# A graph layer's row fetch: a third tile of every second block fetched by row loads instead of a gather

## The diff under test

In the even blocks from 2 to 24 the gather of tile 1 is left out, 12 gathers in all. Its 128 rows are loaded one by one into a buffer of their own, half of them during each of the two blocks before: 40 a block on SyncE's queue, which now loads 168 rows a block, and 24 on ScalarE's, which now loads 152. SyncE loads 21 rows behind each edge load instead of 16, and ScalarE five or four behind each seed instead of four. SyncE reads 24 row addresses at a time into registers instead of 32; ScalarE still reads 16. The first multiplication of these blocks is split in two, and its second half waits for the rows of the new buffer.

```diff
-    SPLOAD, ACTLOAD = 32, 16
+    SPLOAD, ACTLOAD = 24, 16
+    SPN, ACTN = P + 40, P + 24
...
-        row_at = nc.dram_tensor("row_at", (NBLK + 2, 2 * P), I32, kind="Internal").ap()
+        row_at = nc.dram_tensor("row_at", (NBLK + 2, SPN + ACTN), I32, kind="Internal").ap()
...
-        row_calc = pair_rows[0:NBLK + 2, 0, :].bitcast(I32)
-        sp_idx = x_ring[0:1, 2, 2, :].bitcast(I32).rearrange("a (z p) -> a z p", z=2)
-        act_idx = x_ring[0:1, 1, 3, :].bitcast(I32).rearrange("a (z p) -> a z p", z=2)
+        third_rows = x_ring[:, 0, 2, :]
+        row_calc = pair_rows[0:NBLK + 2, :, :].rearrange("p t d -> p (t d)").bitcast(I32)[:, 0:SPN + ACTN]
+        sp_idx = [x_ring[0:1, 2, 2 + z, :].bitcast(I32)[:, 0:SPN] for z in range(2)]
+        act_idx = [x_ring[0:1, 1 - z, 3, :].bitcast(I32)[:, 0:ACTN] for z in range(2)]
...
             def load_sp_indices(b, z):
-                sp.dma_start(sp_idx[:, z, :], row_at[bass.ds(b, 1), 0:P]).then_inc(sp_idx_loaded[z], 16)
+                sp.dma_start(sp_idx[z], row_at[bass.ds(b, 1), 0:SPN]).then_inc(sp_idx_loaded[z], 16)
 
             held = [None]
 
-            def fetch_rows(z, first, rows=16):
+            def fetch_rows(z, first, rows=SPN // 8):
                 for n in range(first, first + rows):
                     if n % SPLOAD == 0:
                         held[0] = nc.values_load_multi_w_load_instructions(
-                            sp_idx[0:1, z, n:n + SPLOAD], engines=[nc.sync.engine], min_val=0, max_val=(N - 1) * ROW,
+                            sp_idx[z][0:1, n:n + SPLOAD], engines=[nc.sync.engine], min_val=0, max_val=(N - 1) * ROW,
                             skip_runtime_bounds_check_because="src holds row numbers of x")[1]
-                    sp.dma_start(row_pair[z][n:n + 1, 0, :].bitcast(U8), row_in_table(held[0][n % SPLOAD])
-                                 ).then_inc(sp_landed[z], 16)
+                    if n < P:
+                        sp.dma_start(row_pair[z][n:n + 1, 0, :].bitcast(U8), row_in_table(held[0][n % SPLOAD])
+                                     ).then_inc(sp_landed[z], 16)
+                    else:
+                        q = n - P + (0 if z else 64)
+                        sp.dma_start(third_rows[q:q + 1, :].bitcast(U8), row_in_table(held[0][n % SPLOAD])
+                                     ).then_inc(sp_third, 16)
 
             def edge_block(b, z, turns):
                 static = isinstance(b, int)
@@ -324,8 +334,11 @@
                         if (c, s) == (0, 1) and not (static and b < 2):
                             sp.wait_ge(out_ready, b - 1)
                             sp.dma_start(x_res, rows_of(x, 2 * b - 4, 2)).then_inc(x_res_loaded, 16)
+                        if (c, s) == (2, 0) and z == 0 and not (static and b == 0):
+                            sp.wait_ge(msg_ready, 32 * b + 1)
+                            sp.sem_inc(third_free, 1)
                         if not (static and b == NBLK - 1):
-                            fetch_rows(1 - z, 32 * c + 16 * s)
+                            fetch_rows(1 - z, (2 * c + s) * (SPN // 8))
             sp.wait_ge(row_at_stored, 16)
             load_sp_indices(1, 1)
             load_sp_indices(2, 0)
...
-            def gather(b, c, s, tiles=TPG):
+            def gather(b, c, s, tiles=TPG, third=False):
                 i = 4 * b + c
                 for j in range(tiles):
                     if j % 4 == 0:
                         if not (isinstance(i, int) and i == 0):
                             pool.wait_ge(msg_ready, 8 * i + 4 * s + 2 * (j // 4) - 6)
                         pool.sem_inc(gather_turn, 1)
+                    if third and j == 1:
+                        continue
                     pool.indirect_dma_start(out=gathered[:, s, j, :], out_offset=None, in_=node_table,
                                             in_offset=bass.IndirectOffsetOnAxis(ap=src_stage[:, c, 8 * s + j:8 * s + j + 1],
                                                                                 axis=0)
                                             ).then_inc(rows_landed[s][j // 4], 16)
 
-            def gather_block(b):
+            def gather_block(b, third):
                 for c in range(4):
                     pool.wait_ge(idx_staged, 4 * b + c + 1)
-                    gather(b, c, 0, 6 if c == 1 and not (isinstance(b, int) and b == 0) else 8)
+                    gather(b, c, 0, 6 if c == 1 and not (isinstance(b, int) and b == 0) else 8, c == 0 and third)
                     gather(b, c, 1, 6 if c == 3 else 8)
-            gather_block(0)
-            with pool.Fori(1, NBLK) as b:
-                gather_block(b)
+            gather_block(0, False)
+            gather_block(1, False)
+            with pool.Fori(1, NBLK // 2) as q:
+                gather_block(2 * q, True)
+                gather_block(2 * q + 1, False)
+            gather_block(NBLK - 1, True)
...
             def load_act_indices(b, z):
-                act.dma_start(act_idx[:, z, :], row_at[bass.ds(b, 1), P:2 * P]).then_inc(act_idx_loaded[z], 16)
+                act.dma_start(act_idx[z], row_at[bass.ds(b, 1), SPN:SPN + ACTN]).then_inc(act_idx_loaded[z], 16)
 
             held = [None]
 
-            def fetch_rows(z, first, rows=4):
+            def fetch_rows(z, first, rows):
                 for n in range(first, first + rows):
                     if n % ACTLOAD == 0:
                         held[0] = nc.values_load_multi_w_load_instructions(
-                            act_idx[0:1, z, n:n + ACTLOAD], engines=[nc.scalar.engine], min_val=0, max_val=(N - 1) * ROW,
+                            act_idx[z][0:1, n:min(n + ACTLOAD, ACTN)], engines=[nc.scalar.engine], min_val=0, max_val=(N - 1) * ROW,
                             skip_runtime_bounds_check_because="src holds row numbers of x")[1]
-                    act.dma_start(row_pair[z][n:n + 1, 1, :].bitcast(U8), row_in_table(held[0][n % ACTLOAD])
-                                  ).then_inc(act_landed[z], 16)
+                    if n < P:
+                        act.dma_start(row_pair[z][n:n + 1, 1, :].bitcast(U8), row_in_table(held[0][n % ACTLOAD])
+                                      ).then_inc(act_landed[z], 16)
+                    else:
+                        q = n - P + 40 + (0 if z else 64)
+                        act.dma_start(third_rows[q:q + 1, :].bitcast(U8), row_in_table(held[0][n % ACTLOAD])
+                                      ).then_inc(act_third, 16)
 
             def seed_block(b, z, turns):
                 done = not (isinstance(b, int) and b < 2)
@@ -519,7 +542,7 @@
                     for j in range(8):
                         seed(4 * b + c, j)
                         if not last:
-                            fetch_rows(1 - z, 32 * c + 4 * j)
+                            fetch_rows(1 - z, 38 * c + 19 * (j // 4) + 5 * (j % 4), 5 if j % 4 < 3 else 4)
...
-            def landed(b, c, s, h):
+            def landed(b, c, s, h, first_quads):
                 if h == 0:
-                    return 64 * (4 * b + c + 1)
+                    return first_quads + 64 * c + 64 if s == 0 else 64 * (4 * b + c + 1)
...
-            def multiply(b, c, u, r, turn):
+            def multiply(b, c, u, r, first_quads, turn, third_turn):
                 i = 4 * b + c
                 m = 8 * i + 2 * u + r
                 s, h, q = u // 2, u % 2, 2 * (u % 2) + r
                 if r == 0:
-                    dve.wait_ge(rows_landed[s][h], landed(b, c, s, h))
+                    dve.wait_ge(rows_landed[s][h], landed(b, c, s, h, first_quads))
...
                 dve.wait_ge(edge_mm, m + 1)
-                nc.vector.tensor_tensor(msg[:, q, :, :], ps_E[q][:], rows, ALU.mult).then_inc(msg_ready, 1)
+                if (c, u, r) == (0, 0, 0) and third_turn is not None:
+                    nc.vector.tensor_tensor(msg[:, q, 0, :], ps_E[q][:, 0, :], gathered[:, s, 2 * q, :], ALU.mult)
+                    dve.wait_ge(sp_third, 16 * 80 * third_turn)
+                    dve.wait_ge(act_third, 16 * 48 * third_turn)
+                    nc.vector.tensor_tensor(msg[:, q, 1, :], ps_E[q][:, 1, :], third_rows, ALU.mult).then_inc(msg_ready, 1)
+                else:
+                    nc.vector.tensor_tensor(msg[:, q, :, :], ps_E[q][:], rows, ALU.mult).then_inc(msg_ready, 1)
...
                 dve.wait_ge(node_stored[z], 16 * stores_in(z))
-            edge_block(0)
+            edge_block(0, 0)
             nc.vector.sem_inc(out_ready, 1)
             dve.wait_ge(idx_loaded, 32)
-            edge_block(1, (1, 1))
-            edge_block(2, (0, 1))
+            edge_block(1, 256, (1, 1))
+            edge_block(2, 496, (0, 1), 1)
             with dve.Fori(0, (NBLK - 3) // 2) as p:
-                edge_block(2 * p + 3, (1, p + 2))
-                edge_block(2 * p + 4, (0, p + 2))
+                edge_block(2 * p + 3, 496 * p + 752, (1, p + 2))
+                edge_block(2 * p + 4, 496 * p + 992, (0, p + 2), p + 2)
```

(21 more changed lines are left out.)

## The program it belongs to

```python
def reference(x, src, dst, edge_attr_128, L0_gnn_W_node, L0_gnn_b_node, L0_gnn_W_edge, L0_gnn_b_edge, L0_gnn_W_out, L0_gnn_b_out):
    # inside: node_features = h, edge_features = edge_attr_128, edge_indices = [src, dst]
    h = jnp.maximum(_layernorm(x, axis=-1), 0.0)           # x: 6250 x 256
    node_t = h @ W_node + b_node                           # 6250 x 256
    edge_t = edge_attr_128 @ W_edge + b_edge               # 206250 x 128 -> 206250 x 256
    messages = node_t[src] * edge_t
    aggregated = jax.ops.segment_sum(messages, dst, num_segments=6250)   # dst is sorted
    return x + aggregated @ W_out + b_out
```

## The kernel as it stood

| | us |
|---|---|
| median of 3 runs (1989.48 to 1994.09) | 1990.32 |
| the profiled execution, its own time | 1985.72 |
| the profiled execution, its span | 1983.9 |
| busy in the span: TensorE matmuls | 1725.9 (87%) |
| busy: GpSimd | 1485.1 (75%) |
| busy: VectorE | 952.6 (48%) |
| busy: ScalarE | 584.7 (29%) |

### Its profile

How to read it: one execution, slowest core, us unless ns; L and a number is a source line. 1 busy time by engine, 2 the same in 40 slices (tenths; PEclk the granted TensorE clock), 3 DMA queues, 4 the chain that set the end, 5 groups by cost and what they waited for, 6 DMA issues and landing times.

```text
span 1983.9 us, 48515 instructions
## 1 busy us (share of the span) xinstructions
PE 1725.9 (87%) x10471; PEld 1537.8 (78%) x10471; DVE 952.6 (48%) x2109; ACT 584.7 (29%) x1027; POOL 1485.1 (75%) x1573
## 2 busy tenths in 40 slices
PE   8779888889888888898888898888888988988987
PEld 6668777778777787787777787887777877877876
DVE  6454444445444445445444444444444444444444
ACT  6523223223233232232232232232232232232231
POOL 7677777777777777777777777777777777777775
PEclk9889999998999999998998998999999998999998
DMA  9755556555555655655555555555555555555554
GB/s 307 246 155 175 167 162 183 173 163 183 173 163 172 184 163 172 183 164 172 175 171 172 174 170 174 173 164 181 171 164 173 173 172 173 172 174 172 161 181 128
DMA packets 138066, 348.59 MB, mean 176 GB/s; under 512 B 36231, under 2 KB 57049, under 8 KB 137817
## 3 DMA queue, kind: packets, MB, share of 16 engines
q0 software_dynamic: 75072, 205.10, 35.3%
q1 hardware_dynamic: 50022, 131.88, 20.4%
q10 hardware_dynamic: 12722, 9.46, 1.6%
HBM read 333.45 MB, written 12.85 MB: 175 GB/s over the span
## 4 chain that ended last, share of the span: by engine, by line
POOL 32%; issue 24%; DMA 18%; PE 12%; DVE 6%; DVEq 3%; ACTq 2%; SPq 1%; ACT 1%; POOLq 0%
POOL gathered L385 32%; DMA gathered<-node_table,src_stage 16%; PE ps_A L952 6%; PE ps_E L938 4%; DVE msg L714 4%; ACTq L508 2%; DMA x_ring<-in_x 1%; DVEq L718 1%; PE ps_E L912 1%; SPq L310 0%; DVE stat L582 0%; DMA x_ring<-row_at 0%; DVE aggT L723 0%; ACT ps_E L468 0%; PE ps_B L979 0%
## 5 line engine op out<-in xcount | busy, mean ns | idle before, releaser
L385 POOL DMA_INDIRECT gathered<-node_table,src_stage x1510 | 1432.0, 948 | 467.0 <-issue 430.4
L952 PEld LDWEIGHTS ps_A<-sel,msg 128*128 128x128 f32 x6440 | 884.2, 202 | 349.2 <-DVE msg L714 184.9
L952 PE MATMUL ps_A<-sel,msg 128*128 128x80 f32 x6440 | 886.0, 284 | 235.7 <-DVE msg L714 234.3
L938 PE MATMUL ps_E<-we_sb,e_sb 128*128 128x256 f32 x3224 | 913.8, 408 | 3.8 <-DMA e_sb<-in_edge 2.1
L468 ACT COPY ps_E<-bias 128x512 f32<-128x512 f32 x802 | 472.4, 589 | 1256.5 <-DVE msg L714 970.0
L714 DVE TENSOR_TENSOR msg<-ps_E,gathered 128x512 f32<-128x512 f32 x755 | 518.3, 687 | 598.0 <-DMA gathered<-node_table,src_stage 542.6
L938 PEld LDWEIGHTS ps_E<-we_sb,e_sb 128*128 128x128 f32 x3224 | 587.8, 202 | 57.5 <-ACT ps_E L468 2.9
L723 DVE TENSOR_TENSOR aggT<-aggT,ps_A 128x160 f32 x403 | 129.6, 322 | 278.6 <-PE ps_A L952 206.0
L682 DVE TENSOR_TENSOR sel<-ps_I,rel 128x320 f32<-128x320 f32 x403 | 193.8, 481 | 48.4 <-issue 44.9
L372 POOL DMA_INDIRECT raw<-in_x,src_early x50 | 47.5, 950 | 15.3 <-issue 14.9
L727 DVE COPY src_stage<-src_all 128x16 int32 (+1 forms) x100 | 18.2, 182 | 65.4 <-ACT aT_sb L490 65.4
(11 more groups left out here) (72 smaller groups left out, 270.8 us busy)
## 6 DMA issues: line engine op xcount, KB each, us to landing
e_sb<-in_edge SPq DMA_DIRECT2D x202, 512.0 KB
pair_rows<-node_table SPq DMA_DIRECT2D x1536, 1.0 KB
pair_rows<-node_table ACTq DMA_DIRECT2D x1536, 1.0 KB
x_ring<-node_table SPq DMA_DIRECT2D x1536, 1.0 KB
x_ring<-node_table ACTq DMA_DIRECT2D x1536, 1.0 KB
gathered<-node_table,src_stage POOLq DMA_INDIRECT x1514, 2.9
x_ring<-in_x SPq DMA_DIRECT2D x12, 512.0 KB, 6.3
node_table<-msg SPq DMA_DIRECT2D x24, 256.0 KB, 5.1
```

The source lines that it names most:

```text
L385: pool.indirect_dma_start(out=gathered[:, s, j, :], out_offset=None, in_=node_table, in_offset=bass.IndirectOffsetOnAxis(ap=src_stage[:, c ...
L938: last = nc.tensor.matmul(ps_E[j % 4][0:TE, t, :], e_sb[:, (j // 4) % 2, c * TE:(c + 1) * TE], we_sb[:], start=False, stop=True, skip_grou ...
L952: last = nc.tensor.matmul(ps_A[u % 2][:, h, 0:WIN], msg[0:TE, j % 4, t, h * P:(h + 1) * P], sel[0:TE, u % 2, 2 * r + t, :], start=(r == 0 ...
```

## A guess before measuring

The prediction took GpSimd's issue of the gathers to bound the kernel: 12 gathers at 1.25 us save 15.0 us, less 3 us for late seeds and edge loads, so 12 us, giving 1978 us, range 1971 to 2000 us.

## Timing with the edit

New time over old: 1.0458, so slower.

| | before | after |
|---|---|---|
| median | 1990.22 us (6 runs) | 2081.55 us (6 runs, 2072.81 to 2090.43) |
| ratio | | 1.0458, 95% interval 1.0433 to 1.0483 |
| span of the profiled execution | 1983.9 us | 2070.8 us |
| mean granted TensorE clock | 0.942 | 0.922 |

The account below looks back on a forecast made before the run.

Parts of the forecast that it names:

- The gathers bound the kernel before, and 12 of them are worth 15 us: GpSimd's queue: its issue of gathers sets the end; 12 fewer at 1.25 us each save 15.0 us.
- SyncE's block fits, 70 us of 74.4 us: SyncE's queue: 54 us a block now, with 40 more rows and smaller reads about 70 us of about 74.4 us.
- The terms for rows and reads: SyncE's block: 40 more rows add 12.8 us; seven reads of 24 at 1.7 us against four of 32 add 3 us.
- 1.5 us: SyncE's block: estimated time for its two other loads, besides rows, reads and edge loads.
- the strongest way to the other side: SyncE's block takes 76 us, not 70; edge loads come late for TensorE, 24 x 1 us; about 2014 us.
- ScalarE's block fits too, 66 us: ScalarE's queue: 24 more rows and about 1.5 reads add 9 us a block, from 57 us to 66 us.
- 3 us for all late seeds and late edge loads: Whole kernel: 3 us taken off the 15 us gain for late seeds and late edge loads, leaving 12 us.
- ScalarE's last four rows of the third tile cost a stall of 2 us in 12 blocks, mostly hidden: Before the next multiplication: rows issued after a block's last message stall it about 2 us, mostly vanishing behind the gathers.

## Review

### Why the prediction was wrong: two issue queues were filled, and GpSimd's gathers no longer set the pace

The main cause: the row loads moved the bound from GpSimd's gathers to SyncE's queue, and ScalarE's queue, nearly full as well, held SyncE back. With only SyncE's extra rows, unused and all gathers kept, the kernel took 2002.47 us, 0.76% or 16 us more than the kernel before beside it (1986.76 us). With only ScalarE's it took 1989.44 us, 0.17% or 3 us more. With both, still unused, it took 2061.22 us, 3.6% or 71 us more. The changed kernel, at 4.6%, adds to this the wait of the split multiplication for the last rows of the third tile, the one that is no longer gathered.

- **The gathers bound the kernel before, and 12 of them are worth 15 us: right.** With the 12 gathers left out and nothing loaded in their place the time was 1970.38 us, 16 us less than 1986.76 us (ratio 0.9920). But this is a gain only where GpSimd sets the pace. With both queues loaded, the kernel took 2065.05 us without these gathers (the rows in use and landed in time) and 2061.22 us with them (the rows unused): no gain can be seen.
- **SyncE's block fits, 70 us of 74.4 us: wrong, and the first step that failed.** Its need, measured with SyncE's extra rows alone, where it never waited for an edge buffer between 400 and 1900 us, was 76.4 us a block; the gathers of a block need 75 us. The terms for rows and reads came near: a row took 0.32 us in the median, a read of 24 addresses 1.69 us against an estimated 1.7 us. The 6 us lie in small pieces, worked out from SyncE's instructions in that run. The step from the last row to the next edge load, 0.30 us in seven places of a block, was not in the sum (2.1 us). The end of a block with its load of row addresses, together with the load of x for the output, takes 2.9 us, not 1.5 us. Rows took 0.33 us in the mean (1.7 us more), and reads and edge loads together took 1.1 us more. The prediction named exactly this overrun, 76 us instead of 70, as the strongest way to the other side, and set 2014 us for it; SyncE's extra rows alone measured 2002 us.
- **ScalarE's block fits too, 66 us, and its share is paid for separately: wrong, and the larger miss.** From its timeline I estimate 72 us. More than its size, its effect was missed: the prediction took each queue against the period by itself, and its sum held 3 us for all late seeds and late edge loads, where the two queues' loads together measured 71 us. A SyncE edge load waits until the products of its buffer are done, products wait for ScalarE's seeds (the copies of the bias), and ScalarE's seeds stand behind its row loads. When SyncE had room, the kernel lost 3 us to a late ScalarE. When SyncE was full, a delay of about 2 us a block before the fifth of its eight edge loads was added to its 76.4 us: 78.8 us a block, and 24 x 2.4 us = 57 us, against about 56 us measured (71 less 16). Taking 19 of ScalarE's 152 rows away, in the first quarter of each block or in the last, brought it back to 2004.07 and 2002.76 us.
- **ScalarE's last four rows of the third tile cost a stall of 2 us in 12 blocks, mostly hidden: the place was right, the size wrong.** The stall was 9.5 us (113.5 us in 12 waits), since the multiplication started only 3.6 to 10.3 us behind the issue of these rows. Some 16 of the 113.5 us were not hidden: with these rows loaded first in the odd blocks the stall was gone, and the time fell from 2081.55 to 2065.05 us.
- **What each misstep was worth, of the 91 us:** SyncE's overrun alone about 16 us, the coupling with ScalarE about 56 us, the stall at the third tile about 16 us; some 3 us are left over, within the spread of the runs, and the 15 us from the gathers never showed.

The Trainium skill says in "DMA: Bandwidth & Descriptors", under "Issuing engines are not separate DMA queues", that starting DMAs from several engines saves only the sequencer's time, "which is usually small relative to the DMA itself". For a single load of 1 KB this case's trace agrees: its issue took 0.32 us, and the last rows were in use 3.6 to 10.3 us later. But 168 of them are 54 us of a queue's 76 us, and here this time set the pace.

Two things stay open. That ScalarE's total counts and not the place of its rows is shown; why the delay always appears at the fifth edge load is only read from the timelines: VectorE's wait for ScalarE's copy of the finished sums, 132.4 us between 400 and 1900 us against 57.8 us before, ends 4.6 us ahead of it, but a kernel with as long a wait took 2002.76 us. And what makes the landing of the last rows take 3.6 to 10.3 us is not isolated: with the 256 KB store moved behind them it was still 7.5 us in the mean.

### What to carry to other kernels

Before work is moved to an engine's issue queue, measure that queue's whole cycle in the trace, from one anchor to the next with its waits taken off, instead of adding up the instructions seen: here small pieces beside them were the 6 us that filled the queue. Two queues that wait for each other through a shared buffer must not both be nearly full; neither's margin can be counted by itself, since each one's delays turn into the other's. And a row load needed by the next instruction must not be the last thing a queue issues behind a wait.

### What the runs showed of the hardware

- A read of row addresses from on-chip memory into registers took 2.06 us for 32, 1.69 us for 24 on SyncE, and on ScalarE 1.20 us (before) or 1.30 us (after) for 16 and 0.82 us for 8. From SyncE's two I estimate 0.56 us for each read and 0.047 us for each address, so smaller reads pay the fixed part more often. The Trainium skill gives a floor of about 600 ns for `tensor_load` in "DMA: Bandwidth & Descriptors", under "Latency and other measured facts"; with 0.56 us the trace comes near.
- Single 1 KB rows were in use as late as 10.3 us after their issue, and the profile puts that wait down to their landing.
